# Hoisting the first causal score product, one softmax maximum for four heads, and undivided weight staging in a fused attention and channel-mix layer

**Trace summary.** One profiled execution on the slowest core, in us unless ns is written; L12 is line 12 of the kernel. 1 busy time (PEld: TensorE's weight loads), 2 busy tenths in 40 slices (PEclk: granted clock), 3 DMA queues, 4 the chain that ended last, 5 costly groups with the idle time before them and its releaser, 6 DMA issues.

```text
span 1944.6 us, 23116 instructions; the slowest of 8 cores (1937.0 to 1944.6 us)
## 1 busy us (share of the span) xinstructions
PE 1291.7 (66%) x8172; PEld 780.1 (40%) x8172; DVE 800.5 (41%) x1857; ACT 546.0 (28%) x1221; POOL 49.8 (3%) x94
## 2 busy tenths in 40 slices
PE   2405595766759586785958677595867759586774
PEld 1203263534426353442635344262534435253442
DVE  2124434345243434524343452534354343434433
ACT  2212231322223232222323222232323223232322
POOL 0110000000000000000000000000000000000000
PEclk9757596876959687785968778595877859586786
DMA  5771000000000000000000000000000000000000
GB/s 158 216 264 40 11 12 22 22 22 22 22 12 12 28 17 22 23 22 11 12 28 17 22 22 23 11 12 33 12 22 22 23 12 12 33 12 22 22 1 22
DMA packets 19584, 65.77 MB, mean 34 GB/s; under 512 B 2704, under 2 KB 4112, under 8 KB 19472
## 3 DMA queue, kind: packets, MB, share of 16 engines
q0 software_dynamic: 12960, 47.19, 7.0%
q1 hardware_dynamic: 6512, 17.12, 2.7%
HBM read 47.52 MB, written 16.78 MB: 33 GB/s over the span
## 4 chain that ended last, share of the span: by engine, by line
PE 51%; DVE 22%; ACT 12%; issue 9%; DMA 5%; DVEq 1%; SPq 0%; ACTq 0%; POOL 0%; POOLq 0%
PE pB L168 17%; PE pA L168 15%; PE pC L168 8%; PE pF L168 4%; DVE hv L838 3%; PE pT L173 2%; PE pD L168 2%; PE pE L168 2%; DVE lnscr L311 2%; ACT xn_bf L896 2%; ACT t_l L671 2%; DVE xn_bf L350 1%; DVE tmp L574 1%; DVE Bm_sb L719 1%; DVE hv_bf L843 1%
## 5 line engine op out<-in xcount | busy, mean ns | idle before, releaser
L503 DVE CAST l_hi<-t_l 128x512 bf16<-128x512 f32 x16 | 6.8, 427 | 365.4 <-ACT t_l L499 365.4
L671 ACT ACTIVATE t_l<-t_e,t_linv 128x64 f32<-128x64 f32 x128 | 34.0, 336 | 420.1 <-DVE t_linv L654 420.1
L168 PE MATMUL pC<-wo_sb,xn_bf 128*128 128x512 bf16 x256 | 111.5, 614 | 28.2 <-ACT xn_bf L896 28.2
L168 PE MATMUL pA<-wrt_sb,fstage 128*128 128x512 bf16 x256 | 62.2, 387 | 65.4 <-DVE xtail L470 65.4
L173 PE MATMUL pT<-identb_sb,xn_bf 128*128 128x128 bf16 x256 | 32.4, 307 | 92.3 <-DVE xnT L374 66.9
L168 PE MATMUL pD<-v_sb,spp 128*64 128x256 bf16 x64 | 19.6, 410 | 96.7 <-ACT o_bf L810 96.7
L896 ACT COPY xn_bf<-pT 128x512 bf16<-128x512 bf16 x64 | 34.5, 589 | 158.2 <-PE pT L173 158.2
L915 DVE TENSOR_TENSOR ob<-pC,fstage 128x512 f32<-128x512 f32 x32 | 22.1, 692 | 137.0 <-PE pC L168 137.0
L168 PE MATMUL pA<-wvt_sb,xnT 128*128 128x512 bf16 x256 | 60.4, 378 | 24.6 <-DVE xnT L530 17.7
L168 PE MATMUL pA<-xnT,wq_sb 128*128 128x256 bf16 x512 | 62.7, 277 | 18.8 <-ACT wq_sb L271 13.0
L168 PE MATMUL pF<-wo_sb,xn_bf 128*128 128x512 bf16 x256 | 75.2, 446 | 0.0
(11 more groups left out here) (172 smaller groups left out, 2660.2 us busy)
## 6 DMA issues: line engine op xcount, KB each, us to landing
out<-ob POOLq DMA_DIRECT2D x32, 512.0 KB, 2.9
xb<-x POOLq DMA_DIRECT2D x30, 512.0 KB, 4.6
stage<-wq POOLq DMA_DIRECT2D x4, 512.0 KB, 7.9
fstage<-wq SPq DMA_DIRECT2D x4, 512.0 KB, 8.5
fstage<-wk SPq DMA_DIRECT2D x4, 512.0 KB, 4.4
stage<-wk POOLq DMA_DIRECT2D x4, 512.0 KB, 5.9
fstage<-wv SPq DMA_DIRECT2D x4, 512.0 KB, 5.6
stage<-wv POOLq DMA_DIRECT2D x4, 512.0 KB, 5.6
```

Source lines behind the costliest of these rows:

```text
L168: e.matmul(out=o, lhsT=l, rhs=r, start=st, stop=sp),
L503: em("vector", lambda e: e.tensor_copy(out=l_hi[:], in_=t_l[:]), waits=[("S", l_all), ("T", scT_free[0])])
L671: em("scalar", lambda e, h=h: e.activation(out=sm_e[:, h * 64:(h + 1) * 64], in_=sm_lg[:, h * 64:(h + 1) * 64], func=AF.Exp, scale=SCALE, ...
```

**Starting point.**

| what | value |
|---|---|
| time, median of 2 runs | 1948.15 us (1945.81 to 1950.49) |
| the profiled execution's time | 1946.57 us |
| its span, slowest core | 1944.6 us (cores 1937.0 to 1944.6) |
| PE busy | 1291.7 us, 66% |
| DVE busy | 800.5 us, 41% |
| ACT busy | 546.0 us, 28% |
| mean granted TensorE clock | 0.751 |
| chain that ended last | PE 51%, DVE 22%, ACT 12%, issue 9%, DMA 5% |

**Reference program.**

```python
xn = _layernorm(x)
q = _swish(xn @ Wq); k = _swish(xn @ Wk); v = xn @ Wv        # 4 heads of 256
f = log_sigmoid(xn @ Wf) / 8;  s = 1 - exp(f)                # 4 heads of 64 slots
# per token and head:
hk = hk * exp(f) + k[:, None] * s[None, :]
p  = softmax(q * scale @ hk)
hv = hv * exp(f)[:, None] + s[:, None] * v[None, :]
o  = p @ hv
attn = rms_norm(o) * g_norm_w @ Wo
# channel mix:
xr = mu_r * xn + (1 - mu_r) * x_prev; xk = mu_k * xn + (1 - mu_k) * x_prev
ffn = sigmoid(xr @ W_r) * (square(relu(xk @ W_k)) @ W_v)     # x_prev: xn one token back
out = x + attn + ffn
```

**Modification.**

1. The score product of chunk 0 with its mask multiplication (DVE) goes from the end of `emit_P` to a place between the v projection and the f projection, ahead of the mix in DVE's list. That of chunk 1 (`emit_A(1)`) goes ahead of `emit_R_hb(sc, 0)`.
2. The softmax uses one maximum over all four heads, and one exponential instruction of 256 columns instead of four of 64.
3. Transposes take their PSUM bank by a fixed lane instead of in turn: both halves of the k transposes now use `pT2`.
4. A weight piece is loaded by one DMA of 1 MB instead of two of 512 KB, and cast by one DVE instruction instead of half by DVE and half by ACT.

```diff
-            waits = list(cast_val[n - 2]) if n - 2 >= 0 else []
+            waits = [("V", cast_val[n - 2])] if n - 2 >= 0 else []
...
-                wdma_val[n] = [
-                    wdma(src[:, hh:hh + 1, :], dst[:, hh:hh + 1, :], q,
-                         waits=waits if hh == 0 else (), half=hh) for hh in range(2)]
+            wdma_val[n] = wdma(src, dst, "sync" if n % 2 == 0 else "gpsimd", waits=waits)
...
                 em("vector",
                    lambda e, s=stg, nm=nm, qt=qt: e.tensor_copy(
-                       out=w_sb[nm][:, qt * 2048: qt * 2048 + 1024], in_=s[:, 0:1024]),
-                   waits=[wdma_val[n][0]], inc="V")
-                em("scalar",
-                   lambda e, s=stg, nm=nm, qt=qt: e.copy(
-                       out=w_sb[nm][:, qt * 2048 + 1024: qt * 2048 + 2048],
-                       in_=s[:, 1024:2048]),
-                   waits=[wdma_val[n][-1]], inc="S")
+                       out=w_sb[nm][:, qt * 2048:(qt + 1) * 2048], in_=s[:]),
+                   waits=waits, inc="V")
...
+        def ptb(lane):
+            return (pT, pT2)[lane]
...
# emit_P, after the v projection (and removed from the end of emit_P)
+            pre = {}
+            for h in range(4):
+                for ii in range(2):
+                    g = 2 * h + ii
+                    w = ([("S", qk_done)] + bank_gates(pD)) if (h == 0 and ii == 0) else ()
+                    mm(pD[:, h * 128:(h + 1) * 128],
+                       k_sb[:, g * 256: g * 256 + 128],
+                       q_sb[:, g * 256: g * 256 + 128],
+                       start=(ii == 0), stop=(ii == 1), waits=w,
+                       inc="T" if (h == 3 and ii == 1) else None)
+            pre["a_done"] = val("T")
+            em("vector", lambda e: e.tensor_tensor(out=Am_sb[:], in0=pD[:, 0:512],
+                                                   in1=mask4[:], op=ALU.mult),
+               waits=[("T", pre["a_done"]), CONSTS, ("V", val("V"))], inc="V")
+            reader(pD, "V")
+            pre["am_done"] = val("V")
+
             wg = need_weight("wf")
...
# emit_R_ha
             em("vector", lambda e: e.reduce_max(
-                out=nm4, in_=sm_lg.rearrange("p (h m) -> p h m", h=4), axis=AX,
-                negate=True), waits=[("V", val("V"))])
+                out=nm4[:, 0:1], in_=sm_lg, axis=AX, negate=True),
+               waits=[("V", val("V"))])
...
-            for h in range(4):
-                em("scalar", lambda e, h=h: e.activation(
-                    out=sm_e[:, h * 64:(h + 1) * 64], in_=sm_lg[:, h * 64:(h + 1) * 64],
-                    func=AF.Exp, scale=SCALE, bias=nmS4[:, h:h + 1]),
-                   waits=[("V", nms_done)] if h == 0 else (), inc="S" if h == 3 else None)
+            em("scalar", lambda e: e.activation(
+                out=sm_e, in_=sm_lg, func=AF.Exp, scale=SCALE, bias=nmS4[:, 0:1]),
+               waits=[("V", nms_done)], inc="S")
...
             for half in range(2):
-                bank = next_ptb()
+                bank = ptb(1)
...
             st0 = emit_R_ha(sc, 0, Sp_done, s5_done, pre)
+            pre1 = emit_A(1)
             st0 = emit_R_hb(sc, 0, st0)
-            pre1 = emit_A(1)
             st1 = emit_R_ha(sc, 1, Sp_done, s5_done, pre1)
```

More of the change, by code:

```diff
@@ L140, in build_program @@
         pT2 = ps("pT2", [128, 1024], BF16)
-        sem_names = ("XIN", "XIN2", "WIN", "WIN2", "WIN3", "WIN4", "WC",
-                     "OUT0", "OUT1", "T", "V", "S")
+        sem_names = ("XIN", "XIN2", "WIN", "WIN2", "WC", "OUT0", "OUT1", "T", "V", "S")
         sems = {n: es.enter_context(nc.semaphore(n)) for n in sem_names}
@@ L177, in build_program, with wdma @@
             em("scalar", lambda e: e.preload_act_table(AF.Exp))
-        def wdma(src_ap, dst_ap, queue, waits=(), half=0):
-            sem = {"sync": ("WIN", "WIN3"), "gpsimd": ("WIN2", "WIN4")}[queue][half]
+        def wdma(src_ap, dst_ap, queue, waits=()):
+            sem = "WIN" if queue == "sync" else "WIN2"
             em(queue, lambda e, s=src_ap, d=dst_ap: e.dma_start(out=d, in_=s),
@@ L222, in issue_wdma @@
             stg = fstage if n % 2 == 0 else stage2
-            q = "sync" if n % 2 == 0 else "gpsimd"
-            waits = list(cast_val[n - 2]) if n - 2 >= 0 else []
+            waits = [("V", cast_val[n - 2])] if n - 2 >= 0 else []
             if nm == "wf":
@@ L227, in issue_wdma @@
                 dst = stg[:].rearrange("p (i c) -> p i c", i=8)
-                wdma_val[n] = [wdma(src, dst, q, waits=waits)]
             else:
@@ L244, in plan_cast @@
             stg = fstage if n % 2 == 0 else stage2
+            waits = [wdma_val[n]]
             if nm == "wf":
                 em("vector", lambda e, s=stg: e.tensor_copy(out=wf_sb[:], in_=s[:]),
-                   waits=[wdma_val[n][-1]], inc="V")
-                cast_val[n] = [("V", val("V"))]
+                   waits=waits, inc="V")
             elif nm == "wo":
@@ L256, in plan_cast @@
                            scalar1=gn[:, (i % 2):(i % 2) + 1]),
-                       waits=[wdma_val[n][iq], CONSTS], inc="V")
-                cast_val[n] = [("V", val("V"))]
+                       waits=waits + [CONSTS], inc="V")
             elif nm == "wvt":
@@ L262, in plan_cast @@
                        out=w_sb["wvt"][:, qt * 2048:(qt + 1) * 2048], in0=s[:], scalar1=0.5),
-                   waits=list(wdma_val[n]), inc="V")
-                cast_val[n] = [("V", val("V"))]
+                   waits=waits, inc="V")
             else:
@@ L267, in plan_cast @@
                    lambda e, s=stg, nm=nm, qt=qt: e.tensor_copy(
-                       out=w_sb[nm][:, qt * 2048: qt * 2048 + 1024], in_=s[:, 0:1024]),
-                   waits=[wdma_val[n][0]], inc="V")
-                em("scalar",
-                   lambda e, s=stg, nm=nm, qt=qt: e.copy(
-                       out=w_sb[nm][:, qt * 2048 + 1024: qt * 2048 + 2048],
-                       in_=s[:, 1024:2048]),
-                   waits=[wdma_val[n][-1]], inc="S")
-                cast_val[n] = [("V", val("V")), ("S", val("S"))]
+                       out=w_sb[nm][:, qt * 2048:(qt + 1) * 2048], in_=s[:]),
+                   waits=waits, inc="V")
+            cast_val[n] = val("V")
             if n + 2 < len(WQ):
@@ L302, in build_program @@
         hvbf_done = [0]
+        hkbf_done = [0]
         out_n = [0]
@@ L363, in emit_P0_trans @@
                 for r in range(2):
-                    bank = next_ptb()
+                    bank = ptb(r)
                     for ii in range(4):
@@ L394, in emit_qk @@
                     if d == 0:
-                        w = list(wg) + [("V", xnT_doneV), ("S", xnT_doneS)]
+                        w = [("V", wg), ("V", xnT_doneV), ("S", xnT_doneS)]
                         if i % 2 == 0:
@@ L416, in emit_P @@
             emit_qk("wk", k_sb, need_weight("wk"), xnT_doneV, xnT_doneS)
+            qk_done = val("S")
             wg = need_weight("wv")
@@ L424, in emit_P @@
                         if d == 0:
-                            w = list(wg) + [("V", xnT_doneV), ("S", xnT_doneS)] + bank_gates(bank)
+                            w = [("V", wg), ("V", xnT_doneV), ("S", xnT_doneS)] + bank_gates(bank)
                         mm(bank[:, 0:512],
@@ L454, in emit_P @@
             em("vector", lambda e: e.tensor_copy(out=xnprevT[:, 1:2048], in_=xnT[:, 0:2047]),
-               waits=list(allw) + [CONSTS])
+               waits=[("V", allw), CONSTS])
             em("vector", lambda e: e.tensor_copy(
@@ L589, in emit_P @@
                 xin_val[c] = xin_val[pf[-1]]
-            pre = {}
-            for h in range(4):
[L594 to L607, removed]
             return Sp_done, s5_done, pre
@@ L627, in emit_R_ha @@
                     for ii in range(2):
+                        wi = ([("V", hkbf_done[0])] if (h == 0 and ii == 0) else ())
                         mm(pC[:, j * 256 + h * 64: j * 256 + h * 64 + 64],
@@ L631, in emit_R_ha @@
                            hk_bf[:, (ii * 4 + h) * 64: (ii * 4 + h) * 64 + 64],
-                           start=False, stop=(ii == 1),
+                           start=False, stop=(ii == 1), waits=wi,
                            inc=("T" if (h == 3 and ii == 1) else None))
@@ L651, in emit_R_ha @@
             em("vector", lambda e: e.reduce_max(
-                out=nm4, in_=sm_lg.rearrange("p (h m) -> p h m", h=4), axis=AX,
-                negate=True), waits=[("V", val("V"))])
-            em("vector", lambda e: e.tensor_scalar_mul(out=nmS4, in0=nm4, scalar1=SCALE),
+                out=nm4[:, 0:1], in_=sm_lg, axis=AX, negate=True),
+               waits=[("V", val("V"))])
+            em("vector", lambda e: e.tensor_scalar_mul(out=nmS4[:, 0:1], in0=nm4[:, 0:1],
+                                                       scalar1=SCALE),
                waits=[("V", val("V"))], inc="V")
             nms_done = val("V")
-            bank = next_ptb()
+            bank = ptb(0)
```

(1 more changed line is left out.)

**Outcome.** Change in run time: +5.4%.

| what | before | after |
|---|---|---|
| time, median | 1948.57 us | 2051.09 us |
| ratio of the times | | 1.054, 95% interval 1.0512 to 1.0569 |
| span of the slowest core in the profiled execution | 1944.6 us | 2049.4 us |
| PE busy | 1291.7 us | 1312.9 us |
| DVE busy | 800.5 us | 813.5 us |

The kernel is 102.5 us slower. The forecast was 2080 us with a range of 2040 to 2112. In some executions, whatever the kernel, the four cores of a die ran at a lower granted clock and the time was longer; the ratios leave these out, and every trace is of an execution without it.

A forecast was written before the change was run, and what follows sets the result against it. Matrix products were taken to bound the projections, a serial chain on three engines the recurrence. 1948 + 168 (mix and clock) - 48 (savings) + 14 (start-up) = 2082 us, given as 2080, range 2040 to 2112.

The forecast's parts named there:

- The mix exposed: Projections: DVE's token-shift mix, now behind the mask multiplication, ends after the wrt projection could start: +9.2 us per superchunk.
- The clock falls in the hole: TensorE's wait before the wrt projection: the granted clock drops and slows the matmuls behind it, +2 us per superchunk.
- The recurrence saves 3 us per superchunk: Recurrence: chunk 0's mask and product 1.4 us, chunk 1's about 0.6, wider exponentials about 0.5 per chunk; -48 us in all.
- The start: Start-up: undivided casts, and the weight stream held by the mask multiplication behind the v projection, an estimated +14 us.
- The strongest way to the other side: Projections: if the mix still overlapped them, only the savings and the start-up would be left, 1914 us; no chance given.
- the case without the clock's part: Whole kernel: the forecast sum without the time added for the lower granted clock in TensorE's wait, 2052 us.

**Why the prediction was right.**

The main cause is DVE's program order. The changed kernel puts the mask multiplication of the score product ahead of the token-shift mix (the blend of each token with the one before it, input of the wrt projection) in DVE's list. That multiplication waits for a product that TensorE finishes only after the v projection, so a mix of 9.3 us that ran beneath the q and k projections now runs after the v projection, while the wrt projection waits for it: 200.1 us of waits in 16 superchunks, where before there were 65.4 us in the first one alone. With the clock that falls in these waits, the projections cost 163 us more in 15 periods; what the change saves elsewhere takes 59 off. With that one instruction put behind the mix, and all else of the change kept, the kernel took 1889.99 us instead of 2051.09. With the hoisted product and multiplication alone in the kernel before, it took 2105.08 us. The times below are cut at the cast to `l_hi`, which each superchunk has once near the end of its projections, and at the activation table load ahead of the first Silu eviction, with which the next superchunk's projections begin to be read out.

- *The mix exposed, +9.2 us per superchunk.* Right. From that table load to the last tanh, behind the wrt projection, the changed kernel with 32 added matmuls in TensorE's wait, which kept the clock at 1.00, took 37.53 us and the kernel before 28.33: +9.20, of which 0.45 is the score product itself and 8.75 the wait. Reading where a DVE instruction's releaser ends, and moving all that stands behind it in the list to that point, gave the figure from the rows of before.
- *The clock falls in the hole, TensorE's wait for the mix, +2 us.* Right in mechanism, near in size. The forecast took the price from a stretch of the recurrence with 3.22 us of matmuls in 9; the wait for the mix had 0.41 in 9. There the granted clock was 0.68 on the mean and 0.50 behind it, and the first group of eight wrt matmuls took 3.57 us; it took 1.89 with the wait filled by matmuls. It cost 1.5 to 2.3 us per superchunk. The forecast of +11.2 for both stands against +10.90 measured, 163 us in 15 periods against 168. But this part is not simply there to be had back: when the wait was filled, half of it returned as slower matmuls in the next output projection, and the kernel gained 14.8 us, not 28.
- *The recurrence saves 3 us per superchunk, -48.* Right, a little small. The mean from the `l_hi` cast to the next superchunk's table load fell by 3.57 us, and the stretch behind the last cast by 5.1, together -58.7 us. By the starts of the instructions, as means over 15 periods: the logits come 1.39 us earlier, since the score product and its mask no longer stand there (1.4 forecast; 1.43 with the hoist alone in the kernel before); the way from the logits to the sum of the exponentials is 0.59 us shorter in chunk 0 and 0.55 in chunk 1, where one exponential of 508 ns replaced a chain of four of 336 (0.5 forecast); and the second chunk's logits come 0.65 us sooner behind the first chunk's cast to `hk_bf`, as its mask multiplication is done by then (0.6 forecast). Of the rest, about 0.4 us, 0.3 lies in the matmuls of the two output projections, which meet the clock at another phase.
- *The start, +14 us.* This is the step that failed; it measured 0 on the slowest core, where the first `l_hi` cast came at 171.8 us instead of 171.9, and -3.3 us on the mean of the eight cores (166.4 instead of 169.7). The term was the sum of two guesses without a row behind them, and the two parts have different signs. The undivided loads with their casts on DVE alone were taken for a cost and are a gain: alone in the kernel before they brought the first `l_hi` cast to 165.9 us, and the kernel to 1936.25. The mask multiplication ahead of the cast of wf is a cost: the hoist alone brought that point to 177.4 us. One is 6.0 us less, the other 5.5 us more (on the mean of the eight cores 7.5 less and 3.4 more). With the multiplication behind the mix, and the undivided loads kept, the point was at 164.2 (mean 162.1).
- *The strongest way to the other side, 1914 us if the mix still overlapped.* The mix did not overlap, as said. Where an experiment made it overlap, the kernel took 1890 us; 22 of the 24 us of difference are the term of the start, which was +14 and came out at -7.7.

The sum of the forecast, 2082 us, lay 31 us above the measured time: 14 from the start, 11 from the savings and 5 from the projections; the spans differ by 104.8 us and the medians by 102.5, and that is the rest. That 2052 us, named in the forecast for the case without the clock's part, is the measured time is luck: the clock's part was there, and the start and the savings made up for it.

**What to carry to other kernels.**

Before you put an instruction earlier on an in-order engine, look up when its operand is produced, and what stands behind it in that engine's list: everything there moves to that time, even when it was free to run long before. Here a multiplication of 0.69 us, moved to leave a chain where it cost 1.4, took a 9.3 us block out of its cover; behind the block, the same gain came without that loss. The same holds for a cast shared out to a second engine: a cast that waits in ACT's list behind TensorE's evictions holds the load stream, although ACT is idle most of the time.

**What the runs showed of the hardware.**

- In a stretch of 9 us with 0.41 us of matmuls in it (TensorE's wait for the mix), the granted clock of TensorE fell from 1.00 to 0.50, that is from 2.4 to 1.2 GHz, and the group of eight 512-column matmuls behind it took 3.57 us instead of 1.73. The Trainium skill, "TensorE: Matmul & The Clock Gate", section "What's actually happening", says that the clock has just these two states; every stretch of the clock records, on all eight cores of the six profiled kernels, stood at 1.0 or 0.5.
- The same page of the Trainium skill, section "Seeing it yourself", warns that a die with three or more cores in dense matmuls is held at 1.95 GHz, 13/16 of 2.4. No stretch of the six traces shows that: all eight cores run dense projections, no clock record lies between 0.5 and 1.0, the kernel before holds 1.0 for up to 54.6 us on end on every core, and eight matmuls of 512 columns take 1.73 us there. For these executions the measurement decides; whether the limit acted in executions that left no trace is not known.
- Not expected: keeping the clock up in one place moved the moment at which it rose in another. With TensorE's wait for the mix filled by 32 added matmuls, the two output groups at the end of the thirteenth superchunk took 3.57 and 2.99 us instead of 3.22 and 1.73, and 12 of 15 superchunks ended with some 6.5 us for both groups together, instead of 3 of 15. What the filled wait saved in the projections, 1.70 us per period on the mean (42.66 to 40.96), was offset by 0.83 us there (77.29 to 78.12).
